# A GRU recurrence whose high-half matmuls stream their sixteen columns twice

### What is the reference?

```python
def step(h, xs):
    xzt, xrt, xht = xs
    z = jax.nn.sigmoid(xzt + h @ U_z + vz)
    r = jax.nn.sigmoid(xrt + h @ U_r + vr)
    hh = jnp.tanh(xht + r * h @ U + vh)
    h_new = (1.0 - z) * h + z * hh
    return (h_new, h_new)
...
_, out_t = jax.lax.scan(step, h0, xs)
```

### Which lines change?

The high-half matmuls of `recurrence` read the same sixteen columns twice (a broadcast of the moving operand) and write 32 columns: sixteen where they went before and sixteen 256 columns further in the same PSUM bank, which nothing reads. The low-half matmuls and all else stay as they are.

```diff
                     outs = [psg[g][par][:, m * P + step * BATCH:m * P + (step + 1) * BATCH] for m in range(K)]
+                    twice = psg[g][par][:].rearrange("p (a c) -> p a c", a=2)
+                    wide = [P, 2, BATCH]
                     for m in range(K):
+                        both = twice[:, :, m * P + step * BATCH:m * P + (step + 1) * BATCH]
                         for k in range(K):
                             for w in (wh, wl):
-                                pe.matmul(outs[m], w[:, 0, g, k, m * P:(m + 1) * P], high(k), start=False, stop=True,
-                                          skip_group_check=True)
+                                pe.matmul(both, w[:, 0, g, k, m * P:(m + 1) * P], high(k).unsqueeze(1).to_broadcast(wide),
+                                          start=False, stop=True, skip_group_check=True)
                     between()
```

### Where does the old version spend its time?

How to read it: one execution, slowest core, us unless ns; L and a number is a source line. 1 busy time by engine, 2 the same in 40 slices (tenths; PEclk the granted TensorE clock), 3 DMA queues, 4 the chain that set the end, 5 groups by cost and what they waited for, 6 DMA issues and landing times. The chain is left out here.

```text
span 1445.9 us, 45112 instructions
## 1 busy us (share of the span) xinstructions
PE 1331.0 (92%) x18961; PEld 980.5 (68%) x18961; DVE 1086.0 (75%) x4430; ACT 549.3 (38%) x1408; POOL 254.9 (18%) x194
## 2 busy tenths in 40 slices
PE   6799998088799999999999999975999999999996
PEld 3344443044688888888888888862767767767766
DVE  7567999947488888888888888874666666666662
ACT  0357847344223223323223333321444444444442
POOL 0000000046000000000000000005255355355423
PEclk9899999589755555555555555556999999999998
DMA  6000000053300000000000000034145365255213
GB/s 211 1 1 0 1 0 1 4 157 117 121 11 11 11 11 11 11 11 11 11 11 11 11 11 11 11 100 134 22 114 110 42 114 110 41 114 111 41 19 37
DMA packets 50969, 68.29 MB, mean 47 GB/s; under 512 B 9072, under 2 KB 40976, under 8 KB 50512
## 3 DMA queue, kind: packets, MB, share of 16 engines
q0 software_dynamic: 16176, 23.70, 10.4%
q1 hardware_dynamic: 32752, 39.38, 8.5%
q10 hardware_dynamic: 1840, 2.36, 0.5%
HBM read 44.97 MB, written 20.45 MB: 45 GB/s over the span
## 5 line engine op out<-in xcount | busy, mean ns | idle before, releaser
L1262 PE MATMUL ex_ps_f<-all_shared,all_ewh_fc 128*128 128x512 f16 (+1 forms) x768 | 206.7, 346 | 0.5 <-DVE all_shared L1335 0.5
L1207 POOL DMA_INDIRECT ex_got<-state_rows,all_gidx x80 | 86.7, 1083 | 638.9 <-POOLq L1058 614.9
L839 PE MATMUL gru_ps_g<-all_x0h,ffn_R 128*128 128x128 f16 x768 | 194.3, 273 | 4.1 <-PEq L608 4.1
L346 PE MATMUL gu_ps_p<-all_x0h,all_shared 128*128 128x512 f16 x576 | 173.4, 383 | 6.9 <-DVE all_x0l L448 6.9
L1277 PE MATMUL ex_ps_y<-all_ewh_pj,ex_Gl 128*128 128x256 f16 x640 | 174.4, 273 | 0.0
L1277 PE MATMUL ex_ps_y<-all_ewh_pj,ex_Gh 128*128 128x256 f16 x640 | 174.4, 273 | 0.0
L1277 PE MATMUL ex_ps_y<-all_ewl_pj,ex_Gh 128*128 128x256 f16 x640 | 174.4, 273 | 0.0
L1218 POOL DMA_INDIRECT out_dram<-ex_y,all_sidx x80 | 124.6, 1557 | 222.3 <-ACT ex_y L1319 220.1
L1306 ACT ACTIVATE ex_gel<-ex_ps_f,all_fcb 128x512 f32<-128x512 f32 (+1 forms) x192 | 118.0, 615 | 115.5 <-PE ex_ps_f L1262 115.5
L932 ACT ACTIVATE gru_r<-gru_ps_g 128x32 f32<-128x32 f32 x256 | 50.5, 197 | 241.4 <-PE gru_ps_g L854 241.4
L1262 PE MATMUL ex_ps_f<-all_shared,all_ewl_fc 128*128 128x512 f16 (+1 forms) x384 | 133.0, 346 | 0.0
(11 more groups left out here) (197 smaller groups left out, 3208.7 us busy)
## 6 DMA issues: line engine op xcount, KB each, us to landing
all_wst_fc<-in_c_fc_dram SPq DMA_DIRECT2D x8, 1024.0 KB, 6.5
all_wst_pj<-in_c_proj_dram SPq DMA_DIRECT2D x8, 1024.0 KB, 10.6
state_rows<-gru_rows SPq DMA_DIRECT2D x33, 128.0 KB, 1.7
lg_xin<-in_xT_dram SPq DMA_DIRECT2D x8, 512.0 KB, 6.9
dn_xin<-in_xT_dram SPq DMA_DIRECT2D x8, 512.0 KB, 4.3
out_dram<-dn_rows SPq DMA_DIRECT2D x8, 512.0 KB, 3.1
all_shared<-in_iota_dram SPq DMA_DIRECT2D x1, 2048.0 KB, 7.9
out_dram<-all_cst SPq DMA_DIRECT2D x20, 64.0 KB, 1.7
```

What stands on the lines that cost most here:

```text
L346: ins = pe.matmul(ps[bank][:], w, x, start=(n == 0), stop=(n == 3 * K - 1))
L839: pe.matmul(o, w, x, start=(m == 0 and j == 0), stop=True, skip_group_check=True)
L1207: pool.indirect_dma_start(out=got[p][:, t], out_offset=None, in_=table, in_offset=bass.IndirectOffsetOnAxis(ap=gidx[:, n:n + 1], axis=0))\
L1262: ins = pe.matmul(ps_f[u % RFC][:, 0:nt * P], w, x, start=(n == 0), stop=(n == 3 * K - 1))
```

### How long did it take before?

| | before |
|---|---|
| time, median of 3 runs | 1446.31 us (1446.01 to 1447.47) |
| the profiled execution's own time | 1447.68 us |
| its span in the profile | 1445.9 us |
| mean granted TensorE clock over the span | 0.764 |
| TensorE busy | 1331.0 us (92%), 18961 matmuls |
| VectorE busy | 1086.0 us (75%) |
| ScalarE busy | 549.3 us (38%) |

### What was expected?

The prediction took the recurrence, a chain of 256 steps, to wait mostly for VectorE and ScalarE. The regained clock gave 9 us less over 252 steps, 1446.3 - 9 = 1437 us; it predicted 1438 us, range 1434 to 1453.

### What happened to the run time?

Run time stayed within half a per cent, down by 0.40%.

| | before | with the change |
|---|---|---|
| time, median of 12 runs each | 1446.86 us (1445.4 to 1453.31) | 1440.94 us (1439.41 to 1444.5) |
| ratio, with its 95% interval | | 0.9960 (0.9948 to 0.9972) |
| a second set, median of 17 and 6 runs | 1449.25 us | 1441.59 us |
| its ratio | | 0.9943 (0.9926 to 0.9959) |
| span of the profiled execution | 1445.9 us | 1438.6 us |

The kernel is faster by 5.9 us in the first set, 1446.86 - 1440.94, where the interval of the ratio allows 4 to 7.5 us, and by 7.7 us in the second, where it allows 6 to 11 us.

A forecast was written before the change was run, and what follows sets the result against it.

The forecast's parts named there:

- The clock is worth little, 0.037 us a step: In the recurrence, a step takes 2.237 us at half clock and 2.20 us between two sigmoids at full clock.
- The added columns hide behind the weight loads: In the high-half matmuls at half clock, loads follow every 27 ns and thirty-two columns also need 27 ns.
- The fuller array holds the clock: Streaming 2,048 instead of 1,536 columns a step more likely than not holds full clock for most of the recurrence.
- The sum, 252 steps x 0.037 us = 9 us: Over the recurrence, (2.237 - 2.20) us x 252 steps gives 9 us less, 1446.3 - 9 = 1437 us.
- The way to a slower kernel: Clock stays 0.50; 2.5 ns more on each of 16 chain matmuls adds 0.04 us a step: 1456 us; slower 0.21.
- no room: In a step, low-half loads start at 703.06, just when their VectorE operand, begun at 702.81 for 0.19 us, is released.

### Why was the forecast right in its direction and high in its size?

**The main cause.** The change added 512 streamed columns to each step of the recurrence, and TensorE was then granted its full clock in most of it: over 400 to 900 us the granted clock was 0.95 in place of 0.50. Steps take 2.201 us at 1.00 and 2.237 us at 0.50, with or without the change, and 204 of 255 steps now have the former. The recurrence went from 570.4 to 562.4 us, and the kernel from 1446.86 to 1440.94 us. That the clock is the cause and not the wide matmuls was shown by streaming the same 512 columns in four separate matmuls, with the recurrence's own matmuls narrow as before: its full-clock steps took 2.202 us. And with wide high halves in two of the four calls and the clock at 0.50 throughout, steps took 2.239 us.

**The clock is worth little, 0.037 us a step.** This was read from two steps at the start of the kernel before and was right: 2.237 - 2.201 = 0.036 us. A clock twice as fast shortens a step by 1.6%, since the chain waits mostly for VectorE and ScalarE, as the forecast said. Twice in a step the chain runs through a sigmoid or tanh of 0.20 us and three VectorE products of 0.18 to 0.19 us, with their hand-overs 0.749 us at either clock, two thirds of the step. Then come the four low-half matmuls, whose loads start 0.05 us after VectorE's last product at either clock. From the end of that product to the next sigmoid or tanh it is 0.370 us at half clock and 0.352 us at full clock, and twice this difference is the 0.036 us. Here the clock changes little because small matmuls are paced by their loads, 27 ns apart at half clock and (0.27 - 0.10) / 7 = 24 ns apart at the full one. The Trainium skill has such a floor for the matmuls in its page "TensorE: Matmul & The Clock Gate", section "Wait — 56ns, not 53.3ns?": start to start never falls below about 25 ns however few the columns. This trace agrees: the 32-column matmuls of h start 25 ns apart at full clock, in the mean.

**The added columns hide behind the weight loads.** Right. At half clock the loads of a wide high half are 27 ns apart as before, a step with wide high halves takes 2.237 us as before, and with the high halves of two calls wide the kernel stayed at half clock throughout and at a ratio of 0.9999 (0.9984 to 1.0014).

**The fuller array holds the clock.** Right for most of the recurrence. It was a guess more than a reading, since around the recurrence the trace before shows one rise (at 382.3 us, in the matmuls of 128 columns right ahead of the first step) and one fall (at 389.1 us, in the third step), and neither says how far between them the change would land. Widening only the high halves of two calls, or only the low halves, 256 columns more either way, left the clock at 0.50.

**The sum, 252 steps x 0.037 us = 9 us.** This is the step that missed, by its size. It took the clock as held in every step. In the first trace of the change 16 steps were at half clock and 35 between: six of those at half clock lie in the last tile, which has no next one to prepare, and the others around the start of some tiles, where two of the places for matmuls of 128 columns are empty and one has 8-column matmuls for the logits. The 204 steps at full clock bring 204 x 0.036 = 7.3 us and the 35 mixed ones 35 x 0.019 = 0.7, together the 8.0 us of the recurrence; the falls cost 16 x 0.036 + 35 x 0.017 = 1.2 us. With 128-column matmuls put into those thin steps, all 255 steps ran at full clock and the recurrence took 561.6 us, 8.8 us less than before. The rest of the distance to the measured 5.9 us (7.7 us in the second set) is not a cost that any trace shows: the span of the first trace of the change, 1438.6 us, is 7.3 us shorter than that of the kernel before, and a second trace of the change had its full-clock steps at 2.204 us and a recurrence of 563.6 us. The stretch behind the recurrence took 492.5 us in the change's first trace, 491.9 us in its second and 492.0 us before. The stretch ahead of it moved by 5.5 us from execution to execution.

**The way to a slower kernel.** The forecast priced 2.5 ns more on each of 16 wide matmuls on the chain, at half clock, at 0.04 us a step and 1456 us. For the high halves this did not come: they are not on the chain but run while VectorE makes the low half. The forecast took the low-half loads, which start 0.05 us after their operand is finished, for a sign of no room; they start as long after it with wide high halves. A cost did come for the low halves: with those alone wide the clock stayed at 0.50, a step took 2.267 us and the kernel 1455.65 us, ratio 1.0048. The mechanism is another one than the forecast's. The last matmul before a sigmoid or tanh ends later by the time of sixteen columns, 13 ns at half clock, twice a step, and not each matmul a little: from VectorE's last product to the next sigmoid or tanh it was 0.385 us in place of 0.370.

### What carries over to other kernels?

Where TensorE runs thin matmuls back to back at half clock, columns that nothing reads can be streamed behind the weight loads to get the full clock. Compare first the same step at both clocks, as a chain through ScalarE and VectorE leaves little: here 1.6% of a step. Put the added columns on matmuls that a wait or another matmul follows, not on the last one before a reader. Widening existing matmuls was safer here than adding some to every step: 512 columns in four separate matmuls cost 0.2 us in every step at half clock and made the kernel 1.35% slower, in the one placement that was tried. Separate matmuls put only where a step had an empty place did no such harm, at 1439.45 us, a ratio of 0.9934.

### What did the runs show of the hardware that was not expected?

- The granted clock fell and stayed down with the engine never idle by the profile. In the kernel before it was 0.50 in a window in which PE was busy for 100.00 of 100.00 us, with 16-column matmuls; with high and low halves wide it was 1.00 over 500 us. Within the recurrence of the kernel before no two matmuls start more than 0.31 us apart, and the profile's longest pause of PE is 0.09 us. The Trainium skill, "TensorE: Matmul & The Clock Gate", section "HAM oscillation — how this bites in real kernels", traces the fall to gaps in which the engine is idle. In this kernel the measurement decides otherwise: the clock fell without such a gap. The ends of matmuls are modelled in the profile, so pauses in the streaming between two thin matmuls do not show there; whether these count is open.
- Equal numbers of added columns did not hold the clock equally well. As wide matmuls they gave 0.95 over 400 to 900 us, as four separate matmuls a step 0.81. That the longer half-clock steps of the latter delay the return is possible; no run tests it.
- A matmul group's last link is visible down to single columns: sixteen more on the low halves lengthened a step by 0.030 us at half clock and by 2.215 - 2.201 = 0.014 us at the full one, near 2 x 13 ns and 2 x 7 ns.
